# A mixture-of-experts and attention kernel: output accumulators by halves of a batch, and another order of work at the end

### What is the reference?

```python
q = (layernorm(x, g_in) @ Wq) * scale            # 16 heads of 64
k, v = xn @ Wkv, with one null key and value in front
attn = softmax(q k^T + bias, masked)             # float32, 512 x 513 for each head
out = (attn v) as (b, n, 1024)
out = out @ Wo                                   # (b, n, 128)
return x + (out - mean(out)) * rsqrt(var(out) + 1e-5) * g_out
```

### What was edited?

The two accumulators now hold halves: `F_BANK[0]` tiles 0 and 1 of both batches, `F_BANK[1]` tiles 2 and 3 of both. Batch 0's scaling leaves VectorE: ScalarE multiplies the centred tiles by the reciprocal root, and GpSimd adds the residual. VectorE's list in the end is ordered anew, batch 1's statistics are taken by halves, and the last projection signals after each half and waits for batch 0's centring.

```diff
@@ -200,6 +200,7 @@
         wn_ok, kl_ok, v_ok, negnull_ok, mask_ok = sems("wn_ok kl_ok v_ok negnull_ok mask_ok")
         neg_ok, evac_v, inv_ok, head_ok, result_ok = sems("neg_ok evac_v inv_ok head_ok result_ok")
         centre_ok = sem("centre_ok")
+        turned_ok, first_ok = sems("turned_ok first_ok")
 
         q_ps, qhi_ok, qlo_ok, qone_ok = sems("q_ps qhi_ok qlo_ok qone_ok", B)
 
@@ -211,6 +212,7 @@
         bias_view = score_bias.rearrange("h (t p) j -> p h t j", p=P)
         cols = lambda u: slice(u * P, (u + 1) * P)
         half = lambda n: slice(n * S, (n + 1) * S)
+        made = lambda b, u: F_BANK[u // 2][:, cols(2 * b + u % 2)]
 
 
         STEPS = [(m, n) for n in range(B) for m in [SHARED] + list(range(EP))]
@@ -337,7 +339,7 @@
             loop(body)
             for q in range(2 * B - 1):
                 own = slice(q * QT // 2, (q + 1) * QT // 2)
-                sp.wait_ge(result_ok, q + 1)
+                sp.wait_ge(*((first_ok, q + 1) if q < 2 else (result_ok, q - 1)))
                 sp.dma_start(tiles(out)[:, own, :], result[:, own, :]).then_inc(stored, 16)
             sp.wait_ge(stored, 32 * B)
 
@@ -473,8 +475,12 @@
                     inverses(p, b)
 
             loop(body)
-            for n in range(B):
-                rstd_of(2 * B + n + 1, slice(n * QT, (n + 1) * QT))
+            rstd_of(2 * B + 1, slice(0, QT))
+            for part in range(2):
+                two = slice(2 * part, 2 * part + 2)
+                pool.wait_ge(turned_ok, part + 1)
+                pool.tensor_tensor(result[:, two, :], normed[:, two, :], x1[:, two, :], ALU.add).then_inc(first_ok, 1)
+            rstd_of(2 * B + 2, slice(QT, U))
 
         @block.scalar
         def _(act):
@@ -583,7 +589,13 @@
                             nc.scalar.activation(null_exp[:, last[1], :], null_gap[:, last[1], :], ACT.Exp).then_inc(nexp_ok, 1)
 
             loop(body)
-            act.wait_ge(result_ok, 2 * B)
+            act.wait_ge(centre_ok, 1)
+            act.wait_ge(rstd_ok, 2 * B + 1)
+            for u in range(QT):
+                last = nc.scalar.activation(normed[:, u, :], normed[:, u, :], ACT.Copy, scale=rstd[:, u:u + 1])
+                if u % 2:
+                    last.then_inc(turned_ok, 1)
+            act.wait_ge(result_ok, B)
             act.dma_start(tiles(out)[:, U - 2:U, :], result[:, U - 2:U, :]).then_inc(stored, 16)
 
         @block.vector
@@ -804,28 +816,34 @@
                 dve.wait_ge(inv_in[b], 32 * p + 32)
                 nc.vector.tensor_tensor(headsT[:, half(b)], PV_BANK[:], inv_wide[:, b, :], ALU.mult).then_inc(head_ok, 1)
 
-            def last_norm(n):
+            def last_stats(n, part):
+
+                dve.wait_ge(wo_ps, B * (PAIRS - 1) + n + 1 + part)
+                for u in (range(QT) if n == 0 else range(2 * part, 2 * part + 2)):
+                    last = nc.vector.bn_stats(stats[:, n * QT + u, :], made(n, u))
+                step(last)
+
+            def last_means(n, part):
+                for u in (range(QT) if n == 0 else range(2 * part, 2 * part + 2)):
+                    last = nc.vector.bn_aggr(moments[:, n * QT + u, :], stats[:, n * QT + u, :])
+                step(last)
+
+            def last_variance(n):
                 own = slice(n * QT, (n + 1) * QT)
-                dve.wait_ge(wo_ps, B * (PAIRS - 1) + n + 1)
+                nc.vector.tensor_scalar_add(var_eps[:, own], moments[:, own, 1], EPS).then_inc(var_ok, 1)
+
+            def last_centre(n):
                 for u in range(QT):
-                    last = nc.vector.bn_stats(stats[:, n * QT + u, :], F_BANK[n][:, cols(u)])
-                step(last)
-                for u in range(n * QT, (n + 1) * QT):
-                    last = nc.vector.bn_aggr(moments[:, u, :], stats[:, u, :])
-                step(last)
-                nc.vector.tensor_scalar_add(var_eps[:, own], moments[:, own, 1], EPS).then_inc(var_ok, 1)
-
-            def last_centre(n):
-                for u in range(n * QT, (n + 1) * QT):
-                    last = nc.vector.scalar_tensor_tensor(out=normed[:, u, :], in0=F_BANK[n][:, cols(u % QT)],
-                                                          scalar=moments[:, u, 0:1], in1=g_out_row[:],
+                    last = nc.vector.scalar_tensor_tensor(out=normed[:, n * QT + u, :], in0=made(n, u),
+                                                          scalar=moments[:, n * QT + u, 0:1], in1=g_out_row[:],
                                                           op0=ALU.subtract, op1=ALU.mult)
                 last.then_inc(centre_ok, 1)
-                dve.wait_ge(centre_ok, n + 1)
-
-            def last_scale(n):
-                dve.wait_ge(rstd_ok, 2 * B + n + 1)
-                for u in range(n * QT, (n + 1) * QT):
+
+            def second_scale():
+
+                dve.wait_ge(centre_ok, B)
+                dve.wait_ge(rstd_ok, 3 * B)
+                for u in range(QT, U):
                     last = nc.vector.scalar_tensor_tensor(out=result[:, u, :], in0=normed[:, u, :], scalar=rstd[:, u:u + 1],
                                                           in1=x1[:, u, :], op0=ALU.mult, op1=ALU.add)
                     if u % 2:
@@ -845,6 +863,8 @@
                             if i == 2:
                                 keys_lo(1, bank[2], bank[4])
                         done = lagged(p, b, i, LAG)
+                        if p == PAIRS and (b, i) == (0, 3):
+                            last_stats(0, 0)
                         if done and (done[1] + done[2]) % 2 == 1:
                             evacuate(dve, *done)
                         if one and i == 1:
@@ -853,16 +873,19 @@
                             normalise(*two)
                         if i == (3 if (p, b) == (0, 0) else 1) and p < PAIRS and following(p, b):
                             queries_lo(*following(p, b), X_BANK)
-                        if p == PAIRS and (b, i) == (0, 2):
-                            last_norm(0)
                         if p == PAIRS and (b, i) == (0, 4):
+                            last_means(0, 0)
+                            last_variance(0)
+                            normalise_last(0)
                             last_centre(0)
-                            normalise_last(0)
-                            last_scale(0)
                             normalise_last(1)
-                            last_norm(1)
+                            last_stats(1, 0)
+                            last_means(1, 0)
+                            last_stats(1, 1)
+                            last_means(1, 1)
+                            last_variance(1)
                             last_centre(1)
-                            last_scale(1)
+                            second_scale()
 
             loop(body)
 
@@ -1097,11 +1120,14 @@
 
                 p, b = PAIRS - 1, B - 1
                 for u in range(QT):
+                    if u == 0:
+                        pe.wait_ge(centre_ok, 1)
                     if u % 2 == 0:
                         pe.wait_ge(head_ok, ordinal(p, b) + 1 + u // 2)
-                    last = mm(F_BANK[b][:, cols(u)], headsT[:, cols(b * QT + u)], wo_sb[:, bass.ds(p * C, C)],
+                    last = mm(made(b, u), headsT[:, cols(b * QT + u)], wo_sb[:, bass.ds(p * C, C)],
                               False, False, loose=True)
-                last.then_inc(wo_ps, 1)
+                    if u % 2 == 1:
+                        last.then_inc(wo_ps, 1)
 
             def inverse_wide():
 
```

More of the change, by code:

```diff
@@ L805, in normalise @@
                 nc.vector.tensor_tensor(headsT[:, half(b)], PV_BANK[:], inv_wide[:, b, :], ALU.mult).then_inc(head_ok, 1)
-            def last_norm(n):
-                own = slice(n * QT, (n + 1) * QT)
-                dve.wait_ge(wo_ps, B * (PAIRS - 1) + n + 1)
-                for u in range(QT):
-                    last = nc.vector.bn_stats(stats[:, n * QT + u, :], F_BANK[n][:, cols(u)])
-                step(last)
-                for u in range(n * QT, (n + 1) * QT):
-                    last = nc.vector.bn_aggr(moments[:, u, :], stats[:, u, :])
-                step(last)
+            def last_stats(n, part):
[3 more added lines that the diff above has]
+                step(last)
@@ L816, in last_norm @@
+            def last_means(n, part):
[3 more added lines that the diff above has]
+            def last_variance(n):
+                own = slice(n * QT, (n + 1) * QT)
                 nc.vector.tensor_scalar_add(var_eps[:, own], moments[:, own, 1], EPS).then_inc(var_ok, 1)
             def last_centre(n):
-                for u in range(n * QT, (n + 1) * QT):
-                    last = nc.vector.scalar_tensor_tensor(out=normed[:, u, :], in0=F_BANK[n][:, cols(u % QT)],
-                                                          scalar=moments[:, u, 0:1], in1=g_out_row[:],
+                for u in range(QT):
+                    last = nc.vector.scalar_tensor_tensor(out=normed[:, n * QT + u, :], in0=made(n, u),
```

(1 more changed line is left out.)

### What did one profiled run look like?

How to read it: one execution, slowest core, us unless ns; L and a number is a source line. 1 busy time by engine, 2 the same in 40 slices (tenths; PEclk the granted TensorE clock), 3 DMA queues, 4 the chain that set the end, 5 groups by cost and what they waited for, 6 DMA issues and landing times.

```text
span 200.0 us, 4151 instructions
## 1 busy us (share of the span) xinstructions
PE 186.6 (93%) x1257; PEld 145.1 (73%) x1258; DVE 169.1 (85%) x500; ACT 132.4 (66%) x371; POOL 63.1 (32%) x156
## 2 busy tenths in 40 slices
PE   7996999899779999999999999999999999999960
PEld 2684789878656969687786968778696977867840
DVE  6689787888898997988899888979888897968684
ACT  2722540176889788796968779696967979776400
POOL 7390461210552233415223341513332051200212
PEclk9999999999999999999999999999999999999997
DMA  5848900000001371083028207322920641102011
GB/s 137 224 101 285 327 10 0 0 3 2 0 21 39 94 229 52 7 227 142 6 72 251 53 7 183 136 56 56 256 70 3 180 157 36 51 9 56 0 52 52
DMA packets 20535, 18.22 MB, mean 91 GB/s; under 512 B 6041, under 2 KB 16418, under 8 KB 20514
## 3 DMA queue, kind: packets, MB, share of 16 engines
q1 hardware_dynamic: 19714, 17.57, 30.8%
q10 hardware_dynamic: 800, 0.39, 0.7%
HBM read 17.19 MB, written 0.77 MB: 90 GB/s over the span
## 4 chain that ended last, share of the span: by engine, by line
PE 82%; DVE 8%; issue 4%; ACT 3%; POOLq 1%; POOL 1%; DVEq 0%; ACTq 0%
PE bank L872 64%; PE bank L1052 16%; ACT hidden L559 2%; DVE neg_s L776 1%; DVE hidden L625 1%; DVE q_both L713 1%; PE bank L892 1%; DVE score L649 1%; ACT q_both L527 1%; POOLq L61 1%; POOL rstd L387 1%; DVE stats L811 0%; PE bank L967 0%; DVE x_sb L829 0%; PE bank L991 0%
## 5 line engine op out<-in xcount | busy, mean ns | idle before, releaser
L559 ACT ACTIVATE hidden<-neg_s,neg_max 128x512 f32<-128x512 f32 (+3 forms) x128 | 70.7, 554 | 11.7 <-DVE neg_max L776 11.0
L776 DVE CUSTOM_DVE_ANT_0 neg_s<-bank,bias_sb,neg_null_now 128x512 f32<-128x512 f32 (+3 forms) x128 | 65.5, 547 | 10.0 <-PE bank L872 9.7
L1052 PE MATMUL bank<-ident,hidden 128*128 128x128 f32 x320 | 48.6, 275 | 0.4 <-ACT hidden L559 0.2
L872 PE MATMUL bank<-k_hi,q_both 128*128 128x512 f32 (+3 forms) x128 | 45.0, 357 | 2.6 <-DVE neg_max L776 1.4
L1052 PEld LDWEIGHTS bank<-ident,hidden 128*128 128x128 f32 x320 | 36.3, 141 | 3.4 <-issue 1.0
L872 PE MATMUL bank<-probsT,v_sb 128*64 128x256 f32 (+3 forms) x264 | 38.2, 431 | 0.1
L872 PE MATMUL bank<-k_lo,q_one 65*128 65x512 f32 (+3 forms) x128 | 37.5, 323 | 0.0
L262 ACT ACTIVATE probsT<-bank 128x512 f32<-128x512 f32 x40 | 23.7, 593 | 17.6 <-PE bank L1052 17.4
L872 PEld LDWEIGHTS bank<-k_hi,q_both 128*128 128x128 f32 x128 | 24.2, 189 | 9.7 <-issue 5.6
L872 PEld LDWEIGHTS bank<-probsT,v_sb 128*64 128x64 f32 x264 | 16.4, 136 | 17.5 <-issue 16.6
L264 DVE COPY probsT<-bank 128x512 f32<-128x512 f32 x40 | 27.5, 688 | 1.8 <-PE bank L1052 1.8
(11 more groups left out here) (146 smaller groups left out, 231.2 us busy)
## 6 DMA issues: line engine op xcount, KB each, us to landing
bias_sb<-fside_16xSxS_dram SPq DMA_DIRECT2D x8, 512.0 KB, 5.6
inv_wide<-inv_dram SPq DMA_DIRECT2D x30, 128.0 KB, 2.9
bias_sb<-fside_16xSxS_dram SPq DMA_DIRECT2D x8, 384.0 KB, 4.8
bias_sb<-fside_16xSxS_dram SPq DMA_DIRECT2D x8, 256.0 KB, 4.0
bias_sb<-fside_16xSxS_dram SPq DMA_DIRECT2D x8, 128.0 KB, 2.9
wq_sb<-L_cond_Wq_dram SPq DMA_DIRECT2D x1, 512.0 KB, 3.7
wo_sb<-L_cond_Wo_dram SPq DMA_DIRECT2D x1, 512.0 KB, 8.8
out_dram<-x_sb SPq DMA_DIRECT2D x3, 128.0 KB, 1.9
```

The lines of the kernel that those rows point to most:

```text
L559: nc.scalar.activation(probs[:, b, h, at_t[t]:at_t[t] + w], neg_s[:, (b + i) % 2, off:off + w], ACT.Exp, bias=neg_max[:, b, h * QT + t:h * ...
L776: nc.vector.tensor_tensor_reduce(out=neg_s[:, (b + i) % 2, off:off + w], in0=S_BANK[(b + i) % 2][:, off:off + w], in1=bias_sb[:, par, h, a ...
L872: return nc.tensor.matmul(o, a, b, start=start, stop=stop, skip_group_check=loose)
L1052: last = nc.tensor.transpose(T_BANK[(b + i) % 2][:, cols(c)], probs[:, b, h, at:at + P], ident[:])
```

### What were the times without the change?

| | |
|---|---|
| time, median of 3 (lowest to highest) | 201.63 us (201.28 to 201.69) |
| the profiled execution's own time | 201.72 us |
| its span in the profile | 200.0 us |
| TensorE busy | 186.6 us (93%) |
| VectorE busy | 169.1 us (85%) |
| ScalarE busy | 132.4 us (66%) |
| GpSimd busy | 63.1 us (32%) |
| busy from 190.0 to 193.0 us: TensorE, VectorE, ScalarE, GpSimd | 2.52, 2.97, 0.00, 0.66 us |
| busy from 193.0 to 196.0 us: TensorE, VectorE, ScalarE, GpSimd | 0.71, 2.13, 0.00, 0.56 us |

### Did it help?

New time over old: 0.9946, so faster.

The changed kernel takes 200.73 us (median of 13 executions, 200.35 to 201.90) where the kernel before takes 201.63 us (13 executions, 201.16 to 202.95). The ratio of the times is 0.9946 with a 95% interval of 0.9929 to 0.9963: faster by 1.09 us of 201.63, with an interval of 0.75 to 1.43 us. The forecast was 200.4 us, with a range of 199.95 to 200.95.

A forecast was written before the change was run, and what follows sets the result against it. The prediction took a serial chain through TensorE, VectorE and the stores to set the end, no engine being saturated. Gains of 0.67 + 0.72 - 0.1 = 1.29 us from 201.63 us led to 200.4 us, range 199.95 to 200.95.

The forecast's parts named there:

- no engine is saturated in the end, and a serial chain sets it: Last 12 us: no engine saturated; a serial chain through TensorE, VectorE and the stores sets the end.
- the second heads would start at 191.96, released by TensorE, for 0.67 us: VectorE's scaling of the second heads: start at 191.96 instead of 192.63, when TensorE's weighted values end; 0.67 us gained.
- 191.50 for VectorE's own list: VectorE without batch 0's scaling: its list would allow the second heads at 192.63 - 1.13 = 191.50.
- the statistics would follow the heads after 0.5 us instead of 1.22, near 192.45: Batch 1's first two tiles: statistics right after the second heads, while TensorE projects the other two; 0.72 us gained.
- The centring itself ended near 191.6: Batch 0's centring on VectorE, 1.11 us, moved after the first heads: still ends near 191.6.
- taking the statistics in two halves costs 0.1 us: Batch 1's statistics and means on VectorE: splitting them in two adds perhaps 0.1 us of gaps.
- 1.29 us forecast (0.67 + 0.72 - 0.1): Whole gain on the path: earlier second heads 0.67, closer statistics 0.72, less 0.1 us for gaps.
- ScalarE and GpSimd do the work beside the path: Batch 0's scaling: ScalarE idle there; GpSimd's two additions, 0.74 us each, end just before its second reciprocal root.
- the strongest way to a slower kernel: GpSimd's additions at 2.2 us each would delay the second reciprocal root; end near 202.9 us; slower: chance 0.03.

### Why was the prediction right?

The main cause of the gain is that batch 0's last scaling, 1.13 us, left VectorE, whose list is what the end mostly waits for. "The second heads" below are VectorE's scaling of the last pair of heads for the second half of batch 1's tokens; the chain of the end goes from them to TensorE's last projection, batch 1's statistics and its last scaling. With batch 0's scaling put back on VectorE in the changed kernel, the last scaling of batch 1 started 0.76 us later when it stood ahead of the second heads, and 0.62 us later when it stood behind them, of 1.10 us that the whole change gained in the trace. The second of these is clear in the measured times too: 201.24 us, a ratio to the kernel before of 0.9989 (0.9972 to 1.0006) where the whole change has 0.9946 (0.9929 to 0.9963). The move alone, in the kernel before, gained 0.59 us and took the median to 200.87 us (ratio 0.9963, 0.9943 to 0.9983). The rest came from VectorE's earlier evacuation copy (its last copy of transposed probabilities out of PSUM; 0.19 us when undone) and the layout by halves (0.20 us when undone, in the trace; the measured times do not show it). These parts overlap, so they need not add up to 1.10. That the first half's heads now stand ahead of batch 0's centring was not undone by itself.

- **That no engine is saturated in the end, and a serial chain sets it: right as to the chain, not as to VectorE.** From 190 to 193 us in the kernel before, VectorE was busy for 2.97 of 3.00 us, so there the chain waited for VectorE's own list. With the scaling gone, the second heads started 0.93 us earlier, and from the last evacuation copy to the last scaling VectorE waited 0.33 us for TensorE and 0.17 us for GpSimd, and was busy for 5.71 of 6.44 us.
- **That the second heads would start at 191.96, released by TensorE, for 0.67 us: too little.** They started at 191.70, for 0.93 us. The forecast took TensorE's end of the weighted values from the profile before, 2.69 us after their start. It overlooked that the second part of them had waited there, 0.3 us, for VectorE's evacuation copy, which the new order brings forward by 0.48 us; the piece then took 2.38 us. With the copy put back late, it took 2.69 us again and the heads waited 0.36 us for TensorE. The forecast's 191.50 for VectorE's own list is 0.08 us early, since the scaling's row itself starts at 191.58; nothing hung on it. In the changed kernel the heads' row names no wait: TensorE's weighted values (189.27 + 2.38) and the centring ahead of the heads in VectorE's list (190.53 + 1.12) both end at 191.65.
- **That the statistics would follow the heads after 0.5 us instead of 1.22, near 192.45: the time was right by luck, the way to it was not.** They started at 192.45, but 0.75 us after the heads. The projection of the first two tiles was thought to be done when the heads were, so the sum gave it no time of its own. It started only at 191.70, beside them, behind its new wait for batch 0's centring, and its four products take 0.71 us, where the heads take 0.42. VectorE waited 0.33 us for it. So the 0.26 us by which the heads came sooner than forecast were lost again here: two sizes were off and cancelled. The centring itself ended near 191.6, as forecast. With the layout by batch, which needs no such wait, the projection started 3.52 us after batch 0's statistics instead of 3.63, so the wait itself delays it by 0.11 us. The Trainium skill, page "PSUM — Partial Sum Buffer", section "PSUM bank collisions raise a hardware error", asks for such a semaphore between two engines that use the same bank and the same quadrant of its partitions, whatever the columns. No run here took the wait away with both batches in one bank, so the trace shows only its price.
- **That taking the statistics in two halves costs 0.1 us: too little.** This is the term whose error is left in the sum. From the first statistics to the last scaling it was 3.00 us instead of 2.70. Two tiles' statistics took 0.49 us where four took 0.89, two tiles' means 0.25 where four took 0.38, and each stage waits for the one before. With the layout by batch and the statistics taken at once they started 0.48 us later and needed 2.72 us, so that the halves pay back only 0.20 us of their 0.48.
- **The sum: 1.29 us forecast (0.67 + 0.72 - 0.1), 1.10 us in the trace (0.93 + 0.47 - 0.30).** The difference of 0.19 us is the price of the halves, 0.30 instead of 0.1. The medians differ by 0.90 us, and the ratio stands for 1.09 us, with 0.75 to 1.43.
- **That ScalarE and GpSimd do the work beside the path: right.** GpSimd's two additions ran from 192.45 to 193.86, and GpSimd was then idle until the variance came, 0.47 us in its row. The stretching that the forecast named as the strongest way to a slower kernel did not come: an addition took 724 ns, where the nearest row before, of the same shape, had 741. The Trainium skill, page "GPSIMD Engine Reference", section "Key points", says that GpSimd shares its SBUF interfaces with VectorE and contends with VectorE's two-port modes and with its instructions that have two inputs in SBUF. The trace neither bears this out nor contradicts it: beside the additions VectorE took statistics out of PSUM and aggregated them, work with one input. With the layout by batch, four statistics took 0.89 us while the additions ran, as in the kernel before without them.

A lesson of the order: in the kernel before, merely exchanging the scaling with the second heads in VectorE's list gained 0.46 of the 0.59 us that moving it to other engines gained, because VectorE had 0.80 us of idle time behind the heads to take it. In the changed kernel the same exchange gained only 0.14 us over the old place (8.00 against 8.14 us from batch 0's statistics), because that idle time had shrunk to 0.33 us.

What stays open: whether the layout by halves pays at all. The trace gives it 0.20 us, but the kernel without it had a median of 200.46 us against 200.73, timed on different occasions, with ratios of 0.9942 and 0.9946 to the kernel before and intervals that hold both.

### What carries over to other kernels?

Where a chain through one in-order engine sets the end, look for entries ahead of the releasing one that nothing on the chain needs; first try them behind it, where that engine waits for another anyway, and move them to idle engines when no such gap is left. When an entry leaves the list, ask anew which of the engines releases the next step, and whether that engine's own end in the old profile still contains a wait which the new order removes. Splitting a stage in halves to start it earlier costs something in each half: here 0.28 us of the 0.48 us by which it started earlier.

### What did the runs show of the hardware?

The end of the kernel repeats closely: in all eight traces the stages that a variant left alone take the same time to about 0.02 us. The second heads, for one, start 3.63, 3.63 and 3.64 us after batch 0's statistics in the three traces that set them by the same list, and 3.94, 3.94 and 3.93 us in three that let them wait for the weighted values. The start of that end moved between 187.52 and 188.95 us.

One cause of this is the granted clock of TensorE in single executions. In the trace with the evacuation copy late it was 0.95 and 0.88 in the two stretches from 50 to 70 us, and the end began at 188.95 us; in the other seven it was 1.00 there, and the end began at 187.52 to 188.26. The stretch between two of VectorE's reciprocals, from about 55 us on, took 9.49 us in that trace and 8.05 to 8.07 in the other seven. The same product in it, first in the trace with the copy late, then in the one with the layout by batch:

```profile
59.40 0.77 PE L895 MATMUL bank<-k_hi,q_both 128*128 128x512 f32 x1
```

```profile
59.59 0.47 PE L893 MATMUL bank<-k_hi,q_both 128*128 128x512 f32 x1
```

Why the clock was lower in this one execution stays open. So a difference of 0.2 us at the end can be read from the traces here, but not from a dozen timed executions.

GpSimd's additions of 128x256 took 0.72 us each while VectorE worked on PSUM and on its statistics, no longer than the same shape in the kernel before. ScalarE's multiplication of a 128x128 tile by a value for each partition took 390 ns; four of them overlap and filled 1.28 us, longer than the 1.13 us in which VectorE did scaling and addition together.
